# A transformer layer on 8 cores: the transfers' queue gets durations and ranks in the planned order

## The diff under test

Transfers take time on SP in the plan (weights 3.2 us, rows of 512 KB 1.7 or 1.8 us, a store of 1 MB 3.5 us, small ones 0.3 to 0.7 us, before nearly all 0.1 us), and 2.5 times as long in the first 235 us of the plan. Their `late` is shorter in turn. Ranks are spread: both transposes 0 (before 1), loads of weights 8 (before 1), the store of xn3 8, the rows loaded for the second layer norm (`x1_again`) 10, in the last block 25; rows loaded or stored with rank 2 keep it. The number `ahead`, by which the fills of a block may lag at the end of the next block's attention, goes from 40 to 60. No instruction's operands change; the order in the five engines' queues does.

```diff
+    COPIED = 235.0
-                self.op(("q_load", g), {"SP": 0.1}, behind + (...), late=5.0)
+                self.op(("q_load", g), {"SP": 0.7}, behind + (...), 1, late=2.5)
-                self.op(("q_store", tq, p), {"SP": 0.1}, behind_store, late=4.0)
+                self.op(("q_store", tq, p), {"SP": 0.7}, behind_store, 4, late=3.0)
-        self.op(("row_load",), {"SP": 0.1}, [], late=3.0)
+        self.op(("row_load",), {"SP": 0.3}, [], late=3.0)
-            self.op(("bo", j), {"SP": 0.2}, [("split", j)] + (...), late=6.0)
+            self.op(("bo", j), {"SP": 0.6}, [("split", j)] + (...), 3, late=3.0)
-                    self.op(("out", b, tt), {"SP": 0.1}, [...], late=4.0)
-            self.op(("xn3_store", b), {"SP": 0.1}, [...], late=9.0)
+                    self.op(("out", b, tt), {"SP": 1.7}, [...], 2, late=2.0)
+            self.op(("xn3_store", b), {"SP": 3.5}, [...], 8, late=4.0)
-            self.op(("x1", b, tt), {"SP": 0.1}, behind + (...), late=5.0)
+            self.op(("x1", b, tt), {"SP": 1.8}, behind + (...), 2, late=2.2)
-            self.op(("l1_tr", b, tt), {"SP": 1.3}, [("l1_out", b, tt)] + more, 1, late=2.2)
+            self.op(("l1_tr", b, tt), {"SP": 1.4}, [("l1_out", b, tt)] + more, 0, late=2.2)
             if b == 3:
-                self.op(("x1_again", b, tt), {"SP": 0.1}, [("scores", 510)], late=6.0)
+                self.op(("x1_again", b, tt), {"SP": 1.8}, [("scores", 510)], 25, late=4.0)
             else:
-                self.op(("x1_again", b, tt), {"SP": 0.1}, more, late=5.0)
+                self.op(("x1_again", b, tt), {"SP": 1.8}, more, 10, late=4.0)
             self.op(("xb", b, tt), dv(1.22), [("x1_again", b, tt)], 6)
-            self.op(("l3_tr", b, tt), {"SP": 1.3}, [...], 1, late=2.2)
+            self.op(("l3_tr", b, tt), {"SP": 1.3}, [...], 0, late=2.2)
-            o = self.op(("issue", name), {"POOL" if name[0] == "Wq1" else "SP": 0.1}, behind, 1)
-            self.op(("load", name), {}, [("issue", name)], late=6.5)
+            o = self.op(("issue", name), {"POOL" if name[0] == "Wq1" else "SP": 3.2}, behind, 8)
+            self.op(("load", name), {}, [("issue", name)], late=2.3)
-        head, ahead = 40, 40
+        head, ahead = 40, 60
             length = o.on[e]
+            if e == "SP" and t < self.COPIED:
+                length *= 2.5
```

More of the change, by code:

```diff
@@ L399, in attention @@
                 behind = [("scores", 16 * (g - 3) - 2), ("q_store", tb, p)]
-                self.op(("q_load", g), {"SP": 0.1}, behind + ([("q_load", g - 1)] if g > 8 else []), late=5.0)
+                self.op(("q_load", g), {"SP": 0.7}, behind + ([("q_load", g - 1)] if g > 8 else []), 1, late=2.5)
     def product(self, key, mms, behind, outs, share):
@@ L457, in products @@
             self.op(("split", j), {"DVE": 0.69 if j == 2 else 1.95}, [("split", j - 1)] if j else [("row_out", 1)], 3)
-            self.op(("bo", j), {"SP": 0.2}, [("split", j)] + ([("bo", j - 1)] if j else []), late=6.0)
+            self.op(("bo", j), {"SP": 0.6}, [("split", j)] + ([("bo", j - 1)] if j else []), 3, late=3.0)
         for tq, p in ((2, 6), (3, 6), (2, 7), (3, 7)):
@@ L510, in products @@
                     i = 4 * b + tt
-                    self.op(("out", b, tt), {"SP": 0.1}, [("moe_out", b, tt, 0), ("moe_out", b, tt, 1)], late=4.0)
-            self.op(("xn3_store", b), {"SP": 0.1}, [("lg", b, *self.moe_parts(b)[-1], 3, 7)], late=9.0)
+                    self.op(("out", b, tt), {"SP": 1.7}, [("moe_out", b, tt, 0), ("moe_out", b, tt, 1)], 2, late=2.0)
+            self.op(("xn3_store", b), {"SP": 3.5}, [("lg", b, *self.moe_parts(b)[-1], 3, 7)], 8, late=4.0)
         self.op(("router_a",), {"DVE": 1.3}, [("lg_out", 3, 3, 4)], 0)
@@ L537, in rows @@
             behind = [self.y_after] if b == 0 else [("out", b - 1, tt)]
-            self.op(("x1", b, tt), {"SP": 0.1}, behind + ([("x1", b, tt - 1)] if tt else []), late=5.0)
+            self.op(("x1", b, tt), {"SP": 1.8}, behind + ([("x1", b, tt - 1)] if tt else []), 2, late=2.2)
         order = [("l1", 0), ("l1", 1), ("l1", 2), ("l1", 3), ("l2", 0), ("l2", 1), ("l3", 0), ("l2", 2), ("l3", 1),
@@ L570, in rows @@
             self.op(("l3_out", b, tt), sg(2.26), [("l3_neg", b, tt)] + more, 2)
-            self.op(("l3_tr", b, tt), {"SP": 1.3}, [("l3_out", b, tt), ("up", b, 7, 3, 0, 512, 7)], 1, late=2.2)
+            self.op(("l3_tr", b, tt), {"SP": 1.3}, [("l3_out", b, tt), ("up", b, 7, 3, 0, 512, 7)], 0, late=2.2)
     def chunks(self):
```

## The computation

```python
x = x + 0.5 * ffn(layernorm(x), Ws1, Ws2, W1, W2, Wr)
x = x + attn(layernorm(x), ...)
x = x + 0.5 * ffn(layernorm(x), Ws1, Ws2, W1, W2, Wr)

def ffn(x, ...):                                   # mixture: a shared expert, and routed ones
    out_shared = square(relu(x @ Ws1)) @ Ws2
    top_vals, top_idx = top_k(x @ Wr, 2)
    prob = trunc(softmax(top_vals) spread over 8 experts)
    return out_shared + routed experts weighted by prob

def attn(tokens, ...):                             # 16 heads of 64
    S = (q @ k.T - dist_scale * |t - u|, masked by head) / 8
    A = (softmax(S) @ v) @ Wo + bo
    x = layernorm(tokens + A, ln1_g, ln1_b)
    y = relu(x @ W1 + b1) @ W2 + b2                # 1024 -> 4096 -> 1024
    return layernorm(y + x, ln2_g, ln2_b)
```

## Where the time went without the edit

| what | value |
| --- | --- |
| time, median of 3 runs | 1407.18 us (1401.75 to 1501.23) |
| time of the profiled execution | 1407.7 us |
| its span, slowest core | 1406.1 us (cores 1397.9 to 1406.1) |
| TensorE busy with matmuls | 1241.3 us, 88% |
| VectorE, ScalarE busy | 802.5 us, 799.6 us |
| chain that ended last | TensorE 76%, DMA 11%, VectorE 6%, issue 4% |
| granted TensorE clock, share of full speed, mean | 0.956 |
| TensorE busy in 200 to 300 us, 300 to 400 us | 99.7 us, 76.8 us |
| TensorE busy in 500 to 600 us, 600 to 700 us | 99.6 us, 84.8 us |
| TensorE busy in 1200 to 1300 us | 80.2 us |

### One profiled run, no edit

The page is one execution under the profiler, slowest core; times in us unless marked ns, Lnnn a source line. Parts: engine busy times, 40 slices in busy tenths (PEclk is TensorE's granted clock), DMA queues, the critical chain, the costliest instruction groups (busy, mean ns, idle before and its releaser), DMA issues.

```text
span 1406.1 us, 21177 instructions; the slowest of 8 cores (1397.9 to 1406.1 us)
## 1 busy us (share of the span) xinstructions
PE 1241.3 (88%) x6612; PEld 526.0 (37%) x6612; DVE 802.5 (57%) x1323; ACT 799.6 (57%) x1125; POOL 36.0 (3%) x66
## 2 busy tenths in 40 slices
PE   3899899999648999996989999969899997959995
PEld 1444333333103533332344333333543332435443
DVE  5865044445437655467786553968655557770055
ACT  4755377777643776765556666655566665512212
POOL 1010110000000000000000000000000000000000
PEclk9999999999878999998999999989999998989998
DMA  9967699999983323216752222357422325564425
GB/s 229 243 165 169 111 129 125 135 128 123 166 125 83 102 70 122 94 49 169 223 144 95 94 98 94 98 162 201 120 95 69 120 71 170 165 206 154 179 87 156
DMA packets 115843, 187.68 MB, mean 133 GB/s; under 512 B 55550, under 2 KB 93444, under 8 KB 104840
## 3 DMA queue, kind: packets, MB, share of 16 engines
q1 hardware_dynamic: 87304, 156.77, 37.1%
q0 software_dynamic: 28416, 29.41, 18.6%
HBM read 178.86 MB, written 45.09 MB: 159 GB/s over the span
## 4 chain that ended last, share of the span: by engine, by line
PE 76%; DMA 11%; DVE 6%; issue 4%; ACT 2%; SPq 1%; DVEq 0%; POOL 0%; ACTq 0%; POOLq 0%
PE PS L1035 17%; PE PS L1115 15%; PE PS L1099 14%; PE PS L1021 9%; PE PS L1056 7%; DMA HT<-SG 5%; PE PS L882 4%; PE PS L1079 3%; PE PS L1132 2%; DMA bo<-XT 2%; DMA VV<-Ws 2%; PE PS L1156 1%; PE PS L906 1%; PE PS L927 1%; DMA XT<-x1sp 1%
## 5 line engine op out<-in xcount | busy, mean ns | idle before, releaser
L1649 ACT ACTIVATE EB<-PS 128x1024 bf16<-128x1024 f32 x512 | 502.1, 1020 | 272.9 <-PE PS L1021 253.8
L1369 DVE TENSOR_TENSOR EB<-EB,DP 128x1024 bf16<-128x1024 bf16 x512 | 349.9, 688 | 285.2 <-ACT EB L1649 283.1
L1035 PE MATMUL PS<-EB,VV 128*128 128x512 bf16 x1024 | 309.2, 387 | 32.2 <-DVE EB L1369 30.7
L1099 PE MATMUL PS<-HT,RG 128*128 128x256 bf16 (+1 forms) x1408 | 253.3, 327 | 34.4 <-DMA HT<-SG 34.0
L1115 PE MATMUL PS<-RG,H 128*128 128x512 bf16 x1024 | 240.7, 379 | 0.1
L1099 PEld LDWEIGHTS PS<-HT,RG 128*128 128x128 bf16 x1408 | 137.9, 100 | 145.3 <-issue 52.9
L1021 PE MATMUL PS<-QP,KT 64*128 64x512 bf16 x1024 | 158.1, 387 | 18.1 <-ACT EB L1649 17.7
L1035 PEld LDWEIGHTS PS<-EB,VV 128*128 128x128 bf16 x1024 | 77.8, 98 | 194.0 <-issue 154.0
L1115 PEld LDWEIGHTS PS<-RG,H 128*128 128x128 bf16 x1024 | 98.7, 98 | 124.2 <-issue 7.3
L1687 ACT ACTIVATE H<-PS,sm 128x256 bf16<-128x256 f32 (+1 forms) x121 | 68.5, 570 | 98.0 <-PE PS L1099 96.8
L1443 DVE TENSOR_TENSOR Y<-PS,Y 128x512 f32<-128x512 f32 x64 | 44.0, 688 | 96.1 <-PE PS L1115 95.9
(11 more groups left out here) (142 smaller groups left out, 973.0 us busy)
## 6 DMA issues: line engine op xcount, KB each, us to landing
RG<-wcW SPq DMA_DIRECT2D x64, 1024.0 KB, 5.2
wcW<-W1a POOLq DMA_DIRECT2D x8, 1024.0 KB, 24.4
RG<-wcWo SPq DMA_DIRECT2D x8, 1024.0 KB, 10.1
wcW<-W2a POOLq DMA_DIRECT2D x8, 1024.0 KB, 22.6
Y<-x1sp SPq DMA_DIRECT2D x16, 512.0 KB, 5.4
RG<-wcS SPq DMA_DIRECT2D x8, 1024.0 KB, 6.3
out<-Y SPq DMA_DIRECT2D x16, 512.0 KB, 3.4
XT<-x1sp SPq DMA_DIRECT2D x12, 512.0 KB, 3.7
```

What stands on the lines that cost most here:

```text
L1035: m = te.matmul(K.bank(4 + hh), K.v_weights(uc, 2 * p + hh), K.eb(n)[:, 512 * hh:512 * hh + 512], start=uc == 0, stop=uc == 15, skip_group ...
L1099: m = te.matmul(K.bank(P.bank_of[key])[:, 0:nn], as8(K.slot(kk))[:, dc, 128 * fc:128 * fc + 128], K.HT[:, 512 * dc + lo:512 * dc + lo + nn ...
L1369: ve.tensor_tensor(eb3, eb3, dp, ALU.mult).then_inc(S.pm, 1)
L1649: sc.activation(K.eb(n), K.PS[:, 1024 * sl:1024 * sl + 1024], AF.Exp, bias=-12.0, scale=1.0).then_inc(S.exp, 1)
```

## Measured

The edit saved 3.7% of the run time.

The kernel after takes 1354.59 us, against 1407.57 us before; the ratio is 0.9633 with a 95% interval of 0.9603 to 0.9663. The profiled execution of after took 1352.9 us with a span of 1351.3 us, 54.8 us less than the span before.

A forecast was written before the change was run, and what follows sets the result against it. TensorE was taken to bound the kernel, at 88% of the span. Terms of 14, 11, 8 and 6 us made 39 us, of which 60%, 23 us, was kept: 1407 - 23 = 1384 us, range 1361 to 1410 us.

The forecast's parts named there:

- the transposes overtake weights: In SyncE's transfer queue: transposes no longer stand behind 1 MB weights; excess 11.43 - 4.3 = 7.1 us per transpose in the chain.
- Half of the 28.8 us of waits: TensorE's waits for transposed rows in front of the last mixture layer: half counted as gained, 14 us.
- a third of the 34.0 us: TensorE's waits for transposed rows in front of the first large product: 11 us gained, statistics and normalisation standing behind.
- The 16.4 us wait behind VectorE: Late XT load blocks VectorE in order; lower rank and longer modelled transfer put the row addition later: 8 us gained.
- The store in the last block: Last block, not covered by attention: the store goes ahead of weights, 12.75 - 3.4 = 9.3 us, of which 6 us counted.
- The general discount: Over the whole 39 us: part returns as waits for rows, weights and xn3's store come later; 60% kept, 23 us.
- The way to the other side: First transposes of a block wait for xn3's store, holding SP; ten waits grow from 6.3 to 9 us each: 1434 us.

## Looking back

### Why the prediction was wrong, and what it had right

The direction was right, and so was the reading that TensorE stands still because its next instruction in the planned order is not ready. The time came out 29 us below the forecast of 1384 us and 6 us below the range. Two things failed in the forecast: its sum, which took the two largest terms too small, took off too much for waits that come back, and had no term for the fills kept back; and its main mechanism, that a better place of the transposes in the transfers' queue brings the gain by itself.

The main cause of the 53 us: the orders of all engines were laid out together for what transfers really cost, and TensorE's waiting for transposed rows fell from 62.8 to 17.3 us and its one long wait behind VectorE from 16.4 us to nothing. Taking parts out of the new kernel prices them. Giving the transfers' queue alone its old order cost 25.5 us (1380.13 us), and the waiting for transposed rows rose to 44.1 us; putting the first row addition back to an early place cost 11 us (1365.6 us); keeping 20 fewer fills back cost 12.8 us (1367.4 us). That is 49 of the 53 us. The sum is no proof that the three are independent: each is uncertain by 3 to 6 us, the old queue does not fit the new orders, and fewer fills kept back also changes the other orders.

Point by point:

- The forecast's mechanism was that the transposes overtake weights, and by itself that brought nothing. The kernel before with the new queue alone took 1410.3 us, 0.2% slower, though its transposes landed in 3.3 us in the median instead of 4.3 us. TensorE reaches the fill that needs a transpose at a place that its own order sets; it has to have other work until then. The new queue brings its 25.5 us only with the orders that fit it. The forecast named the reordering of all engines, but apart from the first row addition it counted only what the queue does.
- The size of the transposes' gain was the largest error. Half of the 28.8 us of waits in front of the last mixture layer and a third of the 34.0 us in front of the first large product were counted, 25 us; the two waits fell by 18.9 and 26.6 us, 45.5 us together. The reason given for the low share of the second, that statistics and normalisation would stand behind the transposes, did not hold: TensorE's list after shows no wait for row steps that would be as long.
- The 16.4 us wait behind VectorE was read rightly as the first row addition waiting for its load, and only half was counted, 8 us. With the factor on early transfers taken out, which puts the addition back to an early place, VectorE waits 14.46 us again and the kernel loses 11 us. It did not matter that the load was slow: it took 16.6 us before and 19.2 us after.
- The store in the last block was counted with 6 us, as a gain apart from the transposes. In the trace the two are one chain: it leads from the stores through the reloaded rows and their statistics to the transposes, and the longest of TensorE's waits for transposed rows, which lies there, fell from 15.15 to 5.75 us. With the old queue alone put back it was 14.1 us, so most of these 9.4 us are the queue's.
- The general discount was too large: of the 39 us named, 40% was taken off as coming back in other waits. The waits for transposes and the long one behind VectorE gave 45.5 + 16.4 = 61.9 us, and what came back is 9.3 us of short waits for VectorE's product (14.3 us before, 23.6 us after), 15%. The span fell by 54.8 us.
- The fills kept back (`ahead` from 40 to 60) were not in the sum at all, and no reason was given. Alone in the kernel before they brought about 9 us (1398.47 us), and in the new kernel 12.8 us.
- The way to the other side, the store of xn3 held back by its rank so that SyncE stands in front of the next transposes, did not happen: the median of that store, issue to landing, fell from 13.4 to 7.8 us, and of the ten waits for transposed rows five were left, with a mean of 3.5 us.

The Trainium skill, in "Perfetto Trace Analysis", section "Optimization Strategy", advises to find the gaps of the engine that limits and to make what they wait for start sooner or complete faster. The trace agrees on finding the gaps, and adds a third way: the row that cost 16 us came no faster, and the engine was given other work in front of it.

What stays open: how the 25.5 us split between stores ahead of weights and transposes ahead of weights; what a queue fitted to the old orders would have brought, since the one that was tried there was laid out for the new orders; and how large the ranks' share is. The kernel with all ranks as before took 1362.8 and 1365.3 us, about 10 us more than with the new ranks, with an interval of 0.9616 to 0.9887. The share of the durations was never measured by itself.

### What to carry to other kernels

Where a planned order decides what every engine does next, a transfer that the plan takes as nearly free can cost twice: it stands in the wrong place in its own queue, and the engines that need it are sent to it too early. The new queue alone gained nothing here, and the new orders with the old queue only half, so give the plan the durations that the trace shows and let it lay out all engines again. And look in the waits for one long stop of an in-order engine in front of work that nobody needs yet: moving a single addition of 1.2 us was worth 11 us.

### What the runs showed of the hardware

While GpSimd's copies of the weights ran (DMA share 0.91 from 160 to 437 us in the kernel before, 0.30 from there to 638 us), a row load of 512 KB took 16.6 and 19.2 us, against medians of 3.7 and 3.5 us over all such loads. The Trainium skill, in "DMA: Bandwidth & Descriptors", section "Issuing engines are not separate DMA queues", says that transfers started by different engines run on the same 16 DMA engines and interleave; these numbers fit that, but no run here took the copies away to show it.

The plan's own end was a poor forecast of the time: by it the new kernel ends 5 us later than the old one (1149.9 against 1144.9 us), and it ended 53 us earlier. From 160 us on, the planned part, the old kernel took 1246 us, 101 us more than planned, and the new one 1191 us, 41 us more: the new plan is longer on paper and nearer to what the hardware did.
